# Two attention and feed-forward layers: from stages in loops to one written-out row of turns

### What does this kernel compute?

```python
z = einsum('bsd,bdh->bsh', x, W[cat]) + b[cat][:, None]
for layer in range(2):
    h = shift_token(z)                        # features 64..127 come from the token before
    q, k, v = split(h @ wqkv)                 # 128 -> 3 * 512
    q, k = l2norm(q) * qs, l2norm(k) * ksc
    q, k = rotary_xpos(q, k)
    o = softmax(where(mask, -max, q @ k.T * 8)) @ v
    z = z + o @ wo
    h = shift_token(z)
    h = (h - h.mean()) / sqrt(h.var() + 1e-5) * lg + lb
    a, g = split(h @ w1 + b1)                 # 128 -> 2 * 341
    z = z + (a * gelu(g)) @ w2 + b2
return x + z
```

### What was edited?

- Both layers become one written-out row of turns. In turn t sample n = t - lag of the 64 (32 per layer) takes each attention step, and the norm and feed-forward of a 512-token tile are spread over nine turns of the same row, one tile every four turns, in slots between the attention steps. The first z (mix and condition) of tiles 2 to 7 is computed in the first turns too.
- Values are copied straight into a ring of six vst buffers, with no DMA. Each head's values have a 65th column of ones, so the matmul of probabilities and values also gives the sum of the probabilities. The probabilities are now the stationary operand and the output has tokens on partitions; the division is made on the 128x512 output, which is then transposed (4 transposes more per sample).
- 1/sqrt(variance) is taken on 128x4 elements with tokens on partitions, by GpSimd's power, and spread back by 4 small matmuls per tile. ScalarE has no accumulator reads, no Ln and no Exp in the norm; Gelu comes between exponentials.
- VectorE copies both halves of the transposed probabilities (ScalarE copied one before); the maximum with 1e-24 goes to GpSimd, as do the two shifted copies of the norm.
- The feed-forward uses two PSUM banks, F, and F2, which is also the second bank of Q and K. The norm's bias is folded into the first feed-forward bias.

```diff
-LAG_H, LAG_T, LAG_S, LAG_E, LAG_PT, LAG_PV, LAG_WO = -2, 1, 2, 3, 4, 5, 6
+LAG_H, LAG_T, LAG_S, LAG_E, LAG_PT, LAG_PV, LAG_WO = -2, 1, 2, 3, 4, 4, 5
+RING = 6
+T_MEAN = LAG_WO + BPT
+TURNS = 4 * (NG - 1) + T_MEAN + 8
...
+    QK, VO, X, SC, F, F2 = 0, 2, 3, 5, 7, 1
...
+    def tile_in(t, phase):
+        k = t - T_MEAN - phase
+        return k // 4 if k % 4 == 0 and 0 <= k // 4 < NG else None
...
+        def values(n):
+            pe.wait_ge(pt_copied, n + 1)
+            for k in range(HEADS):
+                at = k % HALVES * (DH + 1)
+                mm = pe.matmul(ps[:, X + k // HALVES, at:at + DH + 1], pT[:, k, :], vst[:, n % RING, head(k), :],
+                               start=True, stop=True)
+            mm.then_inc(o_ready, 1)
...
+        def slot_one(t):
+            for phase, do in ((4, lambda g: up(g, 0)), (5, lambda g: up(g, 2)), (2, spread), (3, lambda g: gate(g, 1))):
...
+        def slot_two(t):
+            user = [g for g in (tile_in(t, 4), tile_in(t, 6), tile_in(t, 3)) if g is not None]
+            if user or t < NT - 1:
+                if t < NS:
+                    pe.wait_ge(rope_read, t + 1)
...
+            for phase, do in ((4, lambda g: up(g, 1)), (6, down), (3, lambda g: gate(g, 2))):
...
+        def slot_three(t):
+            for phase, do in ((0, mean), (1, variance), (2, lambda g: gate(g, 0))):
...
+        for t in range(TURNS):                    # TensorE's turn, each step if its sample exists
+            projections(t, n)                     # lag 0
+            scores(n)                             # LAG_S
+            transpose_qk(t, n)                    # LAG_T
+            slot_one(t)
+            transpose_o(t, n)                     # LAG_WO
+            transpose_p(t, n)                     # LAG_PT
+            slot_two(t)
+            out_proj(n)                           # LAG_WO
+            values(n)                             # LAG_PV
+            slot_three(t)
...
+        def normalise_o(n):                       # VectorE
+            dve.wait_ge(o_ready, n + 1)
+            at_least(dve, ot_ready, n)
+            o = ps[:, X:X + 2, 0:HALVES * (DH + 1)].rearrange("i a (n e) -> i a n e", e=DH + 1)
+            rv = rinv[:, :].rearrange("i (a n) -> i a n", a=2)
+            dve.reciprocal(rv, o[:, :, :, DH]).then_inc(recip_done, 1)
+            dve.wait_ge(recip_done, n + 1)
+            dve.tensor_tensor(on[:, :].rearrange("i (n a d) -> i a n d", a=2, d=DH), o[:, :, :, 0:DH],
+                              rv.unsqueeze(3).to_broadcast([P, 2, HALVES, DH]), ALU.mult).then_inc(o_normed, 1)
...
+        def power(g):                             # GpSimd
+            pool.wait_ge(var_read, g + 1)
+            pool.tensor_tensor(rstd[:, :], vr[:, :], minus_half[:, 0:BPT], ALU.pow).then_inc(rstd_done, 1)
```

### What does the profiler show before the change?

The page is one execution under the profiler, slowest core; times in us unless marked ns, Lnnn a source line. Parts: engine busy times, 40 slices in busy tenths (PEclk is TensorE's granted clock), DMA queues, the critical chain, the costliest instruction groups (busy, mean ns, idle before and its releaser), DMA issues. The chain is left out here.

```text
span 1686.3 us, 27266 instructions
## 1 busy us (share of the span) xinstructions
PE 1549.0 (92%) x8216; PEld 1137.1 (67%) x8216; DVE 1270.7 (75%) x1937; ACT 1052.5 (62%) x2539; POOL 939.3 (56%) x565
## 2 busy tenths in 40 slices
PE   7999999999999993999975899999788799999788
PEld 6888888888888872777753577777433477777533
DVE  6777777777777774777754799999544799999643
ACT  4555555555555551666643799898542699998542
POOL 4353447435734555466652888888000888888101
PEclk9999999999999996999997899999999899999999
DMA  7435222222312212355544000100000000001001
GB/s 209 174 133 196 97 90 87 75 66 62 116 55 66 72 32 85 100 154 164 159 155 115 7 32 31 37 31 31 20 0 7 13 32 31 31 31 38 20 7 44
DMA packets 102607, 122.45 MB, mean 73 GB/s; under 512 B 13771, under 2 KB 75701, under 8 KB 101237
## 3 DMA queue, kind: packets, MB, share of 16 engines
q1 hardware_dynamic: 85764, 90.27, 16.3%
q0 software_dynamic: 8304, 26.88, 5.0%
q10 hardware_dynamic: 8448, 4.20, 0.9%
HBM read 69.08 MB, written 35.46 MB: 62 GB/s over the span
## 5 line engine op out<-in xcount | busy, mean ns | idle before, releaser
L487 PE MATMUL ps<-xl,whi 128*128 128x512 f32 x898 | 333.5, 401 | 1.7 <-DVE xl L986 1.7
L676 ACT ACTIVATE hh<-ps 128x512 fp32r<-128x512 f32 x288 | 172.3, 598 | 251.8 <-DVE ps L770 251.8
L775 DVE TENSOR_TENSOR hl<-ps,hh 128x512 fp32r<-128x512 f32 x288 | 199.2, 692 | 122.0 <-ACT hh L676 117.7
L1172 POOL TENSOR_TENSOR wbig<-wbig 128x1024 f32<-128x1024 f32 x64 | 151.3, 2364 | 162.7 <-DVE wbig L1487 154.8
L487 PE MATMUL ps<-xh,whi 128*128 128x512 f32 x576 | 233.1, 405 | 5.3 <-DVE xl L788 3.1
L487 PE MATMUL ps<-xh,wlo 128*128 128x512 f32 x576 | 227.5, 395 | 0.0
L770 DVE TENSOR_TENSOR ps<-s_buf,ps 128x512 f32<-128x512 f32 x288 | 199.7, 693 | 28.1 <-PE ps L487 23.5
L414 POOL TENSOR_TENSOR zT<-zT,m_buf 128x512 f32<-128x512 f32 x64 | 82.8, 1293 | 246.7 <-DVE m_buf L781 246.4
L1175 POOL TENSOR_TENSOR rr<-ss,minus_half 128x16 f32<-128x16 f32 x64 | 186.2, 2910 | 42.9 <-DVE ss L1513 42.5
L1373 ACT ACTIVATE smp<-smp,nmax 128x128 f32<-128x128 f32 x512 | 198.5, 390 | 2.0 <-DVE nmax L1506 0.6
L487 PEld LDWEIGHTS ps<-xl,whi 128*128 128x128 f32 x898 | 166.8, 190 | 34.3 <-issue 2.0
(11 more groups left out here) (183 smaller groups left out, 3247.9 us busy)
## 6 DMA issues: line engine op xcount, KB each, us to landing
slot_rows<-wbig SPq DMA_DIRECT2D x10, 1690.0 KB, 7.9
vst<-v_all SPq DMA_DIRECT2D x64, 256.0 KB, 2.3
wlo<-low_w POOLq DMA_DIRECT2D x23, 704.0 KB, 4.6
stage<-L_cond_Wg SPq DMA_DIRECT2D x32, 256.0 KB, 2.7
stage<-L_cond_Wu SPq DMA_DIRECT2D x32, 256.0 KB, 3.1
stage<-L_cond_Wd SPq DMA_DIRECT2D x32, 256.0 KB, 4.1
stage<-slot_rows SPq DMA_DIRECT2D x23, 260.0 KB, 4.2
low_w<-low SPq DMA_DIRECT2D x16, 256.0 KB, 4.4
```

The lines of the kernel that those rows point to most:

```text
L487: mm = pe.matmul(out, lhs[0:rows, cols], rhs, start=start and k == 0, stop=stop and k == 2)
L676: act.activation(hh[:, c, :], ps[:, U[c % 2], :], ACT.Copy).then_inc(hi_ready, 1)
L775: dve.tensor_tensor(hl[:, c, :], ps[:, U[c % 2], :], hh[:, c, :].bitcast(F32), ALU.subtract).then_inc(lo_ready, 1)
L1172: pool.tensor_tensor(rot[:, :], t1[:, :], t2[:, :], ALU.add).then_inc(radd, 1)
```

### What were the times without the change?

| | |
|---|---|
| time, median of 3 | 1690.83 us |
| profiled execution, time / span | 1688.04 / 1686.3 us |
| PE busy in the span | 1549.0 us (92%) |
| PEld busy | 1137.1 us (67%) |
| DVE busy | 1270.7 us (75%) |
| ACT busy | 1052.5 us (62%) |
| POOL busy | 939.3 us (56%) |

### What did the forecast say?

TensorE was to become the sole limit: first turn near 908 us, 64 turns with about 13 tiles and waits 681 us, drain about 50, ending near 1639, plus 2 from span to time: 1642 us, range 1608 to 1684.

### Did it help?

New time over old: 1.0128, so slower.

The kernel after took 1709.6 us (median of four runs, 1708.26 to 1719.05) against 1689.63 us for the kernel before beside it: a ratio of 1.0128, 95% interval 1.0092 to 1.0164. I had forecast 1642 us and faster; it is slower, by 1.3%, and the interval leaves out 1. The profiled execution is the slowest of the four, with a span of 1717.2 us against 1686.3, so what follows accounts for 31 us and not for the 20 between the medians. Its granted clock over the span was 0.970, that of the others 0.972 to 0.974.

What follows compares the result with a forecast made beforehand.

Steps and rivals of the forecast that it cites:

- the sole limit of a turn: Full turn: TensorE about 10.7 us, against roughly 9 us on VectorE and less than 9 on the other engines.
- such a turn would take 10.7 us: Full turn on TensorE: 8.2 us for a sample's attention plus 2.5 us for a quarter of a tile.
- a drain of 50 us: End of the kernel: the last five samples and three tiles run as a chain of dependent steps, about 50 us.
- filling the gaps between the stages: Around the norm, TensorE idles, busy 12.80 of 20 us; the change was to fill the norm's gaps.
- TensorE keeps nearly all its work: Whole kernel: TensorE's work stays nearly the same and gains four transposes per sample, some 0.45 us.
- the shared banks: Each turn: two shared banks, with the fixed order and Gelu's table loads, might add waits until a turn takes 12 us.
- 8.2 us for a sample's attention on TensorE: Attention per sample: 8.05 us today, four transposes of some 0.45 us added, values matmuls streaming 65 columns instead of 128.
- the values matmul to get cheaper: Attention's values matmuls, 1.5 us today, would stream 65 columns instead of 128 but load wider weights.
- 681 us, 20 of them for waits: The 64 turns: 525 us of attention and 136 us of tiles, together 661; 3% for waits between engines gives 681.
- a tile cost 10.5 us and not 10.2: Tile work on TensorE: ten matmuls of 0.85 us and about 1.7 us of small ones, 10.2 us.
- The start was right: First turn: starts near 908 us, as the mixing of later tiles moves into the turns.
- The strongest way to the other side: Fixed order, shared banks and Gelu's table loads make turns 12 us, ending near 1726 us; no own chance, slower 0.10.

### Why was the prediction wrong?

I had said that TensorE would be the sole limit of a turn that holds a sample's attention and a quarter of a tile's feed-forward, that such a turn would take 10.7 us, that 64 of them and a drain of 50 us would end near 1639 us, and that filling the gaps between the stages would therefore make the kernel 48 us faster. It was 20 us slower, 1709.6 against 1689.63 us.

**The main cause: the change put more work on the engine that was already full than it took idle time off it.** In the profiled executions TensorE's idle time from the first projection to the end fell from 71.7 to 40.6 us, and its busy time rose from 700.2 to 771.7 us. By the lengths of the groups I put 44 us of that rise down to attention (0.46 us of output transposes and 0.22 us of dearer values matmuls in each of 64 samples), 14 us to the tiles' variance and spread groups, 9 us to mixing and conditioning that moved behind the first projection, and 6 us to more work at half clock; this is an estimate. Before, 29.5 us of the idle time lay in the filling of the two attention pipelines, 14 at their ends, 17 in the two norms and 10 in the two feed-forwards; once a pipeline was full its groups lay end to end. I had forecast that TensorE keeps nearly all its work. I had added up the new turns, but never set the new total of TensorE's work against the old one: the 72 us of idle time were the most that filling could bring.

**That TensorE limits a full turn was right in the main, with one link that my sum left out.** In the 56 turns from 984 to 1643 us it is busy 650.2 of 659.2 us; 6.8 us of the rest are a wait of 0.4 us for VectorE's copy in every fourth turn. With Exp in the place of Gelu, so without ScalarE's table loads, the kernel took 1711.3 us, the same. With three of the four new output transposes left out it took 1713.2 us, also the same: the transposes of Q/K and those of the probabilities share two banks of PSUM, TensorE's output memory, and ScalarE's copy of 1.02 us between them holds the second ones back 2.25 us, a stretch which the new transposes and one feed-forward matmul just fill. With those three transposes left out and the copy cut to 0.60 us the kernel took 1687.3 us, 22 us less. I had named the shared banks only as a risk of added waits. In the old order the Q/K transposes stood at the end of a step and the long projections behind them hid the copy.

**The step that failed: 8.2 us for a sample's attention on TensorE.** This was today's 8.05 us and 0.45 us for four transposes, less a saving in the values matmul. It measured 8.7 us (1.71 and 0.96 for the projections, 1.09 for the scores, 0.93 and 0.46 for the transposes of Q/K and of the output, 0.90 for those of the probabilities, 0.89 for the output projection, 1.73 for the values). I had taken the values matmul to get cheaper than its 1.51 us, as it streams 65 columns instead of 128; it got dearer, 1.73 us. Two things changed with the operands: the weights went from 64 columns to 128, and the heads no longer go to two halves of the array's columns, four heads to each; which of them counts was not separated. The mean weight load of these records rose from 136 to 192 ns. Records of 128-column weights follow each other at 108 ns when they stream 65 columns (1.73 us for 16) and at 109 ns when they stream one (0.87 us for the variance group's 8). The Trainium skill's page "TensorE: Matmul & The Clock Gate" (section "LDWEIGHTS (loading the stationary operand)") says that a load's time goes with the weight's columns, at columns / 1.2 ns; worked out from it, an estimate, that is 107 ns for 128 columns and 53 for 64. With the distances of 108 and 109 ns the trace agrees, with the lengths of the load records, 192 and 136 ns, it does not. The error of 0.5 us is 32 us over 64 turns. With only this matmul's operands swapped back the kernel took 1695.0 us, 14.6 us less; some 8 us of that are shorter turns (45.5 against 46.0 us for four); in the profiled execution of that run the rest goes with the clock, which never fell in the full turns.

**Other terms that were too small.** From the first projection to the end of the 64th turn I had 681 us, 20 of them for waits, and it measured 1643.2 - 904.8 = 738 us. Beside the 32 us: a tile cost 10.5 us and not 10.2, about 4 us; the mixing and conditioning groups, which I had moved into the first turns without counting them, took 0.44 and 0.9 us a tile, about 9 us; and in those first turns, where no feed-forward fills the copy's stretch and ScalarE also has the first z to copy, TensorE waited 16 of 79 us, 7.6 of them for the copies of that z. In all it was idle for 25 of the 738 us. The drain took 73.9 us and not 50, with TensorE idle in 15.7 of them: TensorE's own work in it, the rest of five samples and of three tiles, is 58 us. The start was right, 904.8 against 908 us. Two small slips in the working: 13 tiles of 10.2 us are 133 us and not 136, and 1639 and 2 are 1641. Two readings were off: attention before began at 914.4 us and not near 922, and 8.05 us was the shorter of two steps that alternate, the other taking about 8.2.

**A cost not in the sum: the clock.** In the profiled run the granted clock fell from 2.4 to 1.2 GHz for 3.4 us behind seven of the fourteen variance groups of the full turns, and a projection that takes 1.8 us took 3.5: 1.7 us each, 12 us. Ahead of each fall the engine had waited 0.4 us, then run the values records of 65 columns and 1 us of one-column records; it had done the same ahead of the seven groups without a fall. The cause stays open. With 128 columns in the variance records the clock stayed at 2.4 GHz in all full turns of the profiled execution and the kernel took 1705.1 us, 4.5 us less, a difference which the intervals don't separate, and that execution was the fastest of its four. With the old values matmul and the one-column records it stayed there too, and with fewer transposes and the shorter copy it fell behind one group only. Among its executions the time goes with the clock: 1701.96 us at a mean clock of 0.980, 1709.54 us at 0.973. The Trainium skill's page "TensorE: Matmul & The Clock Gate" says, in "What's actually happening", that the gate follows how busy the array has been recently. By the profile's busy time the trace does not show that here: the engine was busy for 2.50 of the 2.50 us ahead of one of the falls.

**The strongest way to the other side, as I had put it, was not the way.** I had feared waits on the other engines from Gelu's table loads ahead of eight exponentials. They don't show in the changed kernel. They do show when the column of ones is undone, with the sums by the accumulator and the division on VectorE at the start of a turn: 1753.5 us, 44 us more, as VectorE then waits 3.7 us for the exponentials behind the Gelus, 13 times, 48 us in all, and the next projection waits for VectorE. Relative to that form the column of ones gains; whether the division could stand elsewhere in the turn was not tried.

What stays open: the 20 us between before and after are covered by runs that leave work out (22 us by transposes and copy together, 8 us by the values matmul, 4.5 us with 128 columns in the variance records), but the three were not combined, two of them compute something else, the last is not clear of noise, and the tile's new variance and spread groups, 0.9 us more per tile than the old norm, by the groups' lengths, about 14 us, were not undone by themselves.

### What carries over to other kernels?

Before you fill the gaps of an engine that is full elsewhere, add up its busy time in both forms: the idle time is the most that can be won, and a rewrite that pays with records on that engine (transposes, wider weights, spreading by matmul) spends it. Take the price of a small matmul from a record with as many weight columns, and not only from what it streams. And where taking work off a full engine changes nothing, look for a bank whose copy ends at the same instant, and shorten both.

### What I had not expected of the hardware

- Records that stream 1 column cost TensorE nearly what those that stream 128 do: 0.87 and 0.95 us for the variance group's 8, and with 128 columns the projection behind them is 0.08 us shorter. The weights have 128 columns either way.
- The granted clock can fall to 1.2 GHz with no gap in the records: from 1110 to 1112.5 us the engine was busy 2.50 of 2.50 us at a clock of 1.00, and in the 3.5 us behind it 3.50 us at 0.53.
- Swapping a matmul's operands changes its neighbours: with 64-column weights again the group was 0.22 us shorter, the distance ahead of it 0.10 us longer.
- In the run with the division put back, VectorE's multiply of two operands in SBUF, the engines' working memory, took 2.92 us instead of 1.23 in four turns; in the one shown it began 0.06 us behind GpSimd's product of 1.90 us. The Trainium skill's page "SBUF — State Buffer" (section "SBUF: two separate sides") says that such operations take a shared pair of ports in turn, each for its whole length. The trace agrees: 1.84 us of GpSimd's left and 1.1 us of its own. Timelines of the two engines there:

```profile
1302.89 2.92 DVE L1559 TENSOR_TENSOR smp<-smp,rinv 128x1024 f32<-128x1024 f32 x1
```

```profile
1302.83 1.90 POOL L1175 TENSOR_TENSOR qkn<-wbig,rr 128x1024 f32<-128x1024 f32 x1
```
